# An attention, MLP and FFN block: another order of the front, values by half, middle parts cast by ScalarE

### What does this kernel compute?

```python
xn = layernorm(x)                                  # x: (4, 512, 128)
h = layernorm(xn) * g1 + b1
q, k, v = split(h @ Wqkv_a + bqkv_a)               # 16 heads of 8
s = q @ k.T / sqrt(8), masked to the last 128 keys
attn = (softmax(s) @ v) @ Wp_a + bp_a
q, k, v = split(h @ Wqkv_s + bqkv_s)
q = elu(q / sqrt(8)) + 1.0001;  k = elu(k) + 1.0001
ssm = (causal q k.T v / (causal q sum(k) + 1e-6)) @ Wo_s + bo_s
x1 = xn + (attn + ssm) @ Wo + bo
mlp = gelu((layernorm(x1) * gm + bm) @ W1 + b1m) @ W2 + b2m
out = x + x1 + mlp + fp8_fake_quant(xn) @ fp8_fake_quant(ffn_w).T + ffn_b
```

### Which lines change?

The token statistics and reciprocal root of batch 0 come ahead of VectorE's constants; the roots of the later batches are cut in three pieces between score tiles. Two of the stacks' spare rows come from a memset of the whole stack instead of DMA. TensorE makes nine matmuls of ones early. The late weight work moves from steps -4 and -2 to steps 1, 3 and 5, its rows arrive as columns by DMA, and two of its matmul groups go. The values of the window half and of the linear half are projected into one PSUM tile each; the window half is copied by ScalarE without its bias, which is folded into the mixing bias. The middle parts are cast by ScalarE instead of GpSimd. The projections of later batches come one step earlier, values two later.

```diff
-    PREP = {"xT": 0, KA: 1, QA: 2, QS: 4, KS: 6, "v0": 7, "v1": 8, "kT": 10, "kv": 11}
+    PREP = {"xT": -1, KA: 0, QA: 1, QS: 3, KS: 4, "v0": 9, "v1": 10, "kT": 11, "kv": 12}
...
-    V0_AT, V1_AT, KT_AT, KV_AT = -7, -6, -5, -4
-    LATE_COLS_AT, LATE_MIX_AT, LATE_B1_AT = -4, -2, -2
-    XH_AT = {1: -3, 2: 1, 3: 15}
-    XN_AT = {0: 2, 1: 5, 2: 19, 3: 33}
+    KT_AT, KV_AT = -6, -3
+    LATE_COLS_AT, LATE_MIX_AT, LATE_B1_AT = 1, 3, 5
+    XH_AT = {1: -3, 2: 9, 3: 23}
+    XN_AT = {0: 2, 1: 6, 2: 20, 3: 34}
+    RESIDUAL_0_AT = 6
 
...
-    STATS_AT = [b * NT + MIX_AT + 2 for b in range(B - 1)]
+    STATS_AT = [b * NT + MIX_AT + 6 for b in range(B - 2)] + [(B - 2) * NT + MIX_AT + 2]
...
-                for z in range(2):
-                    dst = m[:, z * P:(z + 1) * P]
-                    nc.tensor.matmul(dst, b1b, w_raw[:, z, 2 * P:3 * P], start=True, stop=False)
-                    ins = nc.tensor.matmul(dst, ones[0:1, :], qkv_row[z][:, 2 * P:3 * P], start=False, stop=True)
-                ins.then_inc(misc_full, 1)
+                nc.tensor.matmul(m[:, 0:P], w_raw[:, 0, 2 * P:3 * P], b1b, start=True, stop=False)
+                nc.tensor.matmul(m[:, 0:P], qkv_row[0][:, 2 * P:3 * P], ones[0:1, :], start=False, stop=True)
+                nc.tensor.matmul(m[:, P:2 * P], b1b, w_raw[:, 1, 2 * P:3 * P], start=True, stop=False)
+                nc.tensor.matmul(m[:, P:2 * P], ones[0:1, :], qkv_row[1][:, 2 * P:3 * P], start=False, stop=True)\
+                    .then_inc(misc_full, 1)
 
             def late_columns():
                 pe.wait_ge(late_loaded, LATE_ALL)
                 m = open_misc("late_cols")
                 for k in range(2):
                     nc.tensor.transpose(m[:, k * P:(k + 1) * P], wp[:, k, :], ident[:, :])
-                nc.tensor.matmul(m[:, 256:257], gm_row, ones[0:1, 0:1], start=True, stop=True)
-                nc.tensor.matmul(m[:, 257:258], bm_row, ones[0:1, 0:1], start=True, stop=True)
-                nc.tensor.matmul(m[:, 258:259], bp_row, ones[0:1, 0:1], start=True, stop=False)
-                nc.tensor.matmul(m[:, 258:259], bos_row, ones[0:1, 0:1], start=False, stop=True).then_inc(misc_full, 1)
+                wait_misc_drained(pe, "v_bias")
+                nc.tensor.matmul(m[:, 2 * P:3 * P], wp[:, 0, :], bv_b, start=True, stop=True).then_inc(misc_full, 1)
 
             def late_mix():
                 wait_misc_drained(pe, "late_cols")
-                pe.wait_ge(late_cols_set, 1)
                 m = open_misc("late_mix")
                 for k in range(2):
                     nc.tensor.matmul(m[:, k * P:(k + 1) * P], wpT[:, k, :], wo, start=True, stop=True)
                 nc.tensor.matmul(m[:, 256:384], bsum_b, wo, start=True, stop=False)
-                nc.tensor.matmul(m[:, 256:384], ones[0:1, :], bo_row, start=False, stop=True)
-                nc.tensor.matmul(m[:, 384:512], ones[0:1, :], b2m_row, start=True, stop=False)
-                nc.tensor.matmul(m[:, 384:512], ones[0:1, :], ffnb_row, start=False, stop=True).then_inc(misc_full, 1)
+                nc.tensor.matmul(m[:, 256:384], ones[0:1, :], bo_row, start=False, stop=True).then_inc(misc_full, 1)
 
             def late_b1():
+                pe.wait_ge(mlp_loaded, MLP_ALL)
                 m = open_misc("late_b1")
                 for k in range(FC):
-                    nc.tensor.matmul(m[:, k:k + 1], w1[:, k * P:(k + 1) * P], cols2[:, 1:2], start=True, stop=False)
-                    ins = nc.tensor.matmul(m[:, k:k + 1], b1m_row[:, k * P:(k + 1) * P], ones[0:1, 0:1],
-                                           start=False, stop=True)
+                    ins = nc.tensor.matmul(m[:, k:k + 1], w1[:, k * P:(k + 1) * P], cols2[:, 1:2],
+                                           start=True, stop=True)
                 ins.then_inc(misc_full, 1)
...
 
             pe.wait_ge(rows_loaded, 16 * 4)
-            pe.wait_ge(fill_set, 3)
+            pe.wait_ge(fill_set, 1)
             nc.tensor.matmul(sc[0][:, 0:1], g1_row, ones[0:1, 0:1], start=True, stop=True)
             nc.tensor.matmul(sc[0][:, 1:2], b1_row, ones[0:1, 0:1], start=True, stop=True).then_inc(pre_full, 1)
+
+            for _ in range(9):
+                nc.tensor.matmul(sc[1][:, 0:P], ones[:, :], ones[:, :], start=True, stop=True)
             pe.wait_ge(cols_ready, 2)
...
             pe.wait_ge(ident_ready, 1)
-            turn_tokens(0)
+            m = open_misc(("xT", 0))
+            for n in range(N):
+                pe.wait_ge(xh_chunk, n + 1)
+                ins = nc.tensor.transpose(m[:, n * C:(n + 1) * C], x1_all[:, 0, n, :], ident[:, :])
+            ins.then_inc(misc_full, 1)
             pe.wait_ge(w_ready, 1)
             project(0, KA)
             project(0, QA)
...
+            values(0, 1)
             pe.wait_ge(const_ready, 3)
             for s in range(-LEAD, END + 1):
                 if 0 <= s < NTILE:
                     for t in range(NLIN):
                         if s == b * NT + LIN_AT[t]:
                             lin_scores(b, t)
-                if s == V0_AT:
-                    pe.wait_ge(w_ready, 2)
-                    values(0, 0)
-                if s == V1_AT:
-                    values(0, 1)
                 if s == KT_AT:
                     turn_keys(0)
+                if s == KV_AT:
+                    key_values(0)
                 if s == LATE_COLS_AT:
                     late_columns()
-                if s == KV_AT:
-                    key_values(0)
                 if s == LATE_MIX_AT:
                     late_mix()
                 if s == LATE_B1_AT:
...
-            def spare(k):
-                for i in range(4):
-                    for r in range(6, 8):
-                        fill = ones16 if (i, r) == (KA, 6) else zeros16
-                        sp.dma_start(stacks[i][k][r::8, :, :], fill[:, :]).then_inc(spare_rows[k], 16)
-
-            sp.wait_ge(fill_set, 3)
-            spare(0)
+            def spare(k, i):
+                for r in range(6, 8):
+                    fill = ones16 if (i, r) == (KA, 6) else zeros16
+                    sp.dma_start(stacks[i][k][r::8, :, :], fill[:, :]).then_inc(spare_rows[k], 16)
+
             sp.dma_start(wp[:, 0, :], Wp_a).then_inc(late_loaded, 16)
             sp.dma_start(wp[:, 1, :], Wo_s).then_inc(late_loaded, 16)
             sp.dma_start(wo, Wo).then_inc(late_loaded, 16)
-            sp.dma_start(w1[:, :], W1).then_inc(late_loaded, 16)
-            sp.dma_start(w2[:, :, :], W2.rearrange("(k p) d -> p k d", p=P)).then_inc(late_loaded, 16)
-            sp.dma_start(wf[:, :], ffn_w).then_inc(late_loaded, 16)
+            sp.dma_start(bo_row, bo.rearrange("(a n) -> a n", a=1)).then_inc(late_loaded, 16)
+            sp.wait_ge(fill_set, 3)
+            spare(0, QS)
+            spare(0, KS)
+
+            for k in range(2):
+                sp.wait_ge(stack_cleared[k], 1)
 
...
-            spare(1)
+            spare(1, KA)
+            spare(1, QA)
             for b in range(B):
                 load_maxima(b * N + 1)
+                if b == 0:
+                    sp.dma_start(w1[:, :], W1).then_inc(mlp_loaded, 16)
+                    sp.dma_start(w2[:, :, :], W2.rearrange("(k p) d -> p k d", p=P)).then_inc(mlp_loaded, 16)
+                    sp.dma_start(wf[:, :], ffn_w).then_inc(mlp_loaded, 16)
                 if b + 1 < B:
                     window_stacks(b + 1)
                 else:
                     load_maxima(b * N + 2)
                 load_maxima(b * N + 3)
+                if b == 0:
+                    wait_misc_drained(sp, "late_mix")
+                    sp.wait_ge(b_out_set, 1)
+                    spare(1, QS)
+                    spare(1, KS)
                 if b + 1 < B:
                     linear_stacks(b + 1, QS)
                     load_maxima((b + 1) * N)
...
-            pool.memset(zeros16[:, :], 0.0).then_inc(fill_set, 1)
-            pool.memset(ones16[:, :], 1.0).then_inc(fill_set, 1)
             step(pool.memset(ident[:, :], 0.0))
             pool.affine_select(out=ident[:, :], in_=ident[:, :], pattern=[[-1, P]], compare_op=ALU.not_equal,
                                fill=1.0, base=0, channel_multiplier=1).then_inc(ident_ready, 1)
+            pool.memset(stacks[KA][0][:, :, :].rearrange("p h t -> p (h t)").bitcast(F32), ONE_TWICE)\
+                .then_inc(stack_cleared[1], 1)
+            pool.memset(zeros16[:, :], 0.0).then_inc(fill_set, 1)
+            pool.memset(ones16[:, :], 1.0).then_inc(fill_set, 1)
             pool.memset(ident16[:, :], 0.0).then_inc(const_set, 1)
             pool.memset(mask_win[:, :, :], 0.0).then_inc(const_set, 1)
...
-            def split(b, i):
-                if i in (QA, KA):
-                    wait_misc_drained(pool, (i, b))
-                else:
-                    pool.wait_ge(rest_ready[i], b + 1)
-                pool.tensor_copy(parts[i][:, 1, :], rest[i][:, :]).then_inc(mid_ready[i], 1)
+            def low_part(b, i):
```

(200 more changed lines are left out.)

74 lines of the change are left out of this document (26 added, 48 removed).

### Where does the old version spend its time?

How to read it: one execution, slowest core, us unless ns; L and a number is a source line. 1 busy time by engine, 2 the same in 40 slices (tenths; PEclk the granted TensorE clock), 3 DMA queues, 4 the chain that set the end, 5 groups by cost and what they waited for, 6 DMA issues and landing times.

```text
span 289.9 us, 8370 instructions
## 1 busy us (share of the span) xinstructions
PE 231.5 (80%) x3207; PEld 156.5 (54%) x3207; DVE 194.1 (67%) x860; ACT 169.8 (59%) x295; POOL 154.1 (53%) x201
## 2 busy tenths in 40 slices
PE   1677679888989968965998798289788959999875
PEld 1434377455656545643764465157556646578644
DVE  5967933387976365798464579987874998855330
ACT  5673253799866768762557677227646748722440
POOL 6050500669698767554676754646847566530350
PEclk9996765599999999995899999759979979999999
DMA  5975460043232025022301512122000040010111
GB/s 165 211 211 141 131 181 1 5 120 103 59 105 67 14 65 160 4 61 68 97 6 44 153 35 60 54 57 60 5 3 6 17 132 2 2 36 2 37 36 36
DMA packets 25407, 19.94 MB, mean 69 GB/s; under 512 B 3340, under 2 KB 25239, under 8 KB 25368
## 3 DMA queue, kind: packets, MB, share of 16 engines
q1 hardware_dynamic: 25344, 19.41, 25.4%
q10 hardware_dynamic: 24, 0.01, 0.0%
HBM read 3.29 MB, written 1.05 MB: 15 GB/s over the span
## 4 chain that ended last, share of the span: by engine, by line
PE 53%; DVE 27%; ACT 11%; issue 7%; DMA 0%; ACTq 0%; DVEq 0%
DVE masked_s L1348 8%; PE acc L473 5%; PE acc L633 5%; PE misc L348 5%; PE sc L613 5%; ACT pe_ring L1021 5%; PE acc L498 4%; PE sc L435 4%; PE acc L488 3%; PE sc L417 3%; PE sc L452 3%; PE misc L374 3%; ACT pl_ring L1028 2%; DVE v L1303 2%; PE misc L507 2%
## 5 line engine op out<-in xcount | busy, mean ns | idle before, releaser
L1348 DVE CUSTOM_DVE_ANT_0 masked_s<-sc,mask_band 128x192 bf16<-128x192 f32 x192 | 56.9, 352 | 29.0 <-PE sc L417 28.5
L1021 ACT ACTIVATE pe_ring<-sc 128x1024 f32<-128x1024 f32 x56 | 57.1, 1020 | 14.2 <-PE sc L435 13.8
L882 POOL TENSOR_SCALAR_AFFINE_SELECT pe_ring<-pe_ring 128x512 f32<-128x512 f32 x48 | 31.3, 652 | 50.2 <-ACT pe_ring L1021 50.2
L1028 ACT ACTIVATE pl_ring<-sc 128x1024 f32<-128x1024 f32 x32 | 32.8, 1025 | 15.1 <-PE sc L452 15.1
L890 POOL TENSOR_SCALAR_AFFINE_SELECT pl_ring<-pl_ring 128x1024 f32<-128x1024 f32 x32 | 35.6, 1111 | 8.3 <-ACT pl_ring L1028 8.1
L473 PE MATMUL acc<-pe_ring,v 128*32 128x128 f32 x896 | 37.8, 289 | 0.0
L884 POOL TENSOR_SCALAR_AFFINE_SELECT pe_ring<-pe_ring 128x512 f32<-128x512 f32 x48 | 32.7, 682 | 0.0
L435 PE MATMUL sc<-stack 64*128 64x128 bf16 x448 | 23.6, 228 | 4.3 <-DVE maxc L1348 3.8
L473 PEld LDWEIGHTS acc<-pe_ring,v 128*32 128x32 f32 x896 | 21.9, 112 | 8.9 <-issue 2.0
L435 PEld LDWEIGHTS sc<-stack 64*128 64x128 bf16 x448 | 13.5, 98 | 20.0 <-issue 15.2
L858 POOL CAST parts<-rest 128x512 bf16<-128x512 f32 x16 | 10.6, 662 | 22.6 <-DVE rest L1262 11.9
(11 more groups left out here) (197 smaller groups left out, 471.9 us busy)
## 6 DMA issues: line engine op xcount, KB each, us to landing
stack<-parts SPq DMA_DIRECT2D x96, 128.0 KB, 2.5
stack<-zeros SPq DMA_DIRECT2D x14, 128.0 KB, 3.8
rest<-L_attn_x SPq DMA_DIRECT2D x4, 256.0 KB, 3.7
out<-phi_q SPq DMA_DIRECT2D x4, 256.0 KB, 2.3
xn_all<-L_attn_x SPq DMA_DIRECT2D x3, 256.0 KB, 4.0
w<-L_attn_W SPq DMA_DIRECT2D x2, 256.0 KB
xn_all<-L_attn_x SPq DMA_DIRECT2D x4, 64.0 KB, 1.9
stack<-ones SPq DMA_DIRECT2D x2, 128.0 KB, 3.7
```

Of the source, the lines that this page charges most:

```text
L882: pool.affine_select(out=prev, in_=prev, pattern=[[0, 4], [-1, C]], compare_op=ALU.is_gt, fill=0.0, base=0, channel_multiplier=1)
L1021: nc.scalar.activation(dst, src, ACT.Exp).then_inc(sc_free(use), 1)
L1028: nc.scalar.activation(pl_ring[:, lt % RL, :], sc_of(use)[:, :], ACT.Copy).then_inc(sc_free(use), 1)
L1348: ins = nc.vector.tensor_tensor_reduce(out=masked_s[:, g % 2, o:o + w], in0=sc_of(use)[:, o:o + w], in1=mask, scale=1.0, scalar=2 * NEG, o ...
```

### How long did it take before?

| | before |
|---|---|
| median of 3 runs | 295.37 us (293.79 to 296.25) |
| profiled execution | 291.72 us, span 289.9 us |
| TensorE busy | 231.5 us (80%) |
| VectorE busy | 194.1 us (67%) |
| ScalarE busy | 169.8 us (59%) |
| GpSimd busy | 154.1 us (53%) |
| chain that ended last | TensorE 53%, VectorE 27%, ScalarE 11%, issue 7% |

### Faster or slower?

New time over old: 1.016, so slower.

| | before | after |
|---|---|---|
| median | 294.58 us (4 runs) | 300.28 us (4 runs, 296.8 to 304.67) |
| ratio | | 1.016, 95% interval 1.0085 to 1.0236 |
| profiled execution | 291.72 us, span 289.9 us | 300.25 us, span 298.2 us |

A forecast was written before the change was run, and what follows sets the result against it. The front was taken as a chain of waits, the loop as bound mostly by TensorE's order of work; 295.4 - 6 + 3 + 1 - 2 = 291.4 us, range 285 to 297.

The forecast's parts named there:

- Tile 0 about 6 us earlier: Front: up to 14 us removed from the waits, but VectorE and ScalarE work remains, so tile 0 about 6 us earlier.
- Given back: half of the late work, 3 us: Loop: half of the moved late work lands on TensorE where it is 86% busy, adding 3 us.
- ScalarE 1 us in all: Three later blocks: added casts and values copy, about 3.3 us a block, mostly fit ScalarE's idle time; 1 us added.
- 2 us gained by a denser front raising the clock: Front: denser work may raise TensorE's 0.67 clock, gaining 2 us.
- The stated way to end slower: Scores wait for ScalarE, 2 us a block over four; late work eats the front's gain: 299 us; slower given 0.18.

The follow-up runs named there:

- the first pair: The changed kernel, 1.016 of the time before, and the changed kernel with the late work put back ahead of tile 0, 0.9978.
- all three parts undone: Changed kernel with late work ahead of tile 0, the loop's steps as before and casts of batches 1 to 3 on GpSimd: 0.9756 of the time before.

### Why was the prediction wrong?

The kernel was predicted at 291.4 us, within 285 to 297, and took 300.28 us: 1.6% slower than before, where 1.4% faster was forecast. The slowdown has two causes, and runs that undo them show both. The first is ScalarE's casts of the middle bf16 parts of batches 1 to 3, placed ahead of a tile's exponentials, together with the new order of the loop's steps: the pair costs 2.3 to 2.9% (with the late weight work ahead of tile 0 in all three kernels, 0.9978 of the time before with both, 0.9755 with the old order, 0.9715 with the casts on GpSimd). The second is the late weight work moved into the loop, which costs 1.2 to 1.8% over four pairs of kernels that differ in it alone (1.016 with it in the loop and 0.9978 with it ahead of tile 0, all else as changed). Against them stands the rest of the change, 2.4% faster by itself (0.9756).

- **"Tile 0 about 6 us earlier": right in size, in part for another reason.** It started 5.2 us earlier in the first profile and 7.2 in the second. The statistics came first (batch 0's roots began at 5.81 us for 7.56), and the 3.6 us block of roots left the chain of waits; in the trace with only the late work left in the loop, some 1.4 us of root pieces still stood on it. The place of the late work mattered little: with it put back ahead of tile 0, tile 0 started at 43.6 us in the mean of four traces (42.8 to 45.3), against 42.7 us in the mean of six with it in the loop (41.3 to 45.2). The move bought about 1 us. Its length mattered more. The forecast counted 8.6 us of late matmuls as moved; before, they took 8.4 us of the chain, and in their new form, put back ahead of tile 0, 3.3 us, for the most part since the MLP bias now takes eight matmuls in 1.05 us where it took sixteen in eight pieces of 0.51 us. And with them gone from there TensorE waited in the same place for VectorE's maxima, as this row of the changed kernel shows:

```profile
43.76 0.24 PE L532 MATMUL misc<-ident,c_parts 128*64 128x128 bf16 x1 [1.93 <-DVE c_parts L1422]
```

- **"Given back: half of the late work, 3 us": too small, and priced as busy time.** Half of the 8.6 us that it names would be 4.3 us, not 3; the matmuls themselves are 3.3 us. Steps 0 to 5 took 20.4 to 22.8 us in the six traces with the late work in the loop and 15.5 to 17.5 us in the four with it ahead of tile 0. For the whole kernel, 1.2 to 1.8% is 3.5 to 5.3 us. What the move costs beyond its matmuls is hand-overs (waits of 0.69 and 1.57 us in one step) and, in some traces, a lower clock (0.71 over these steps for 1.00 in the first pair, but 0.71 too with all three parts undone).
- **"ScalarE 1 us in all": the term that failed most.** ScalarE's 11.8 us of idle time in 50 us was read as room. With the old order the casts did cost nothing (0.9755 against 0.9756 with all three parts undone). With the new order they cost 2.7 to 2.8%, some 8 us (0.9978 against 0.9715, 1.016 against 0.9883). There the cast of the linear queries falls into step 8, in front of exponentials that TensorE waits for; it waited 1.53 us for 1.02, and steps 5 to 14 took 34.07 us for 31.08. Putting the casts behind the exponentials on the same engine took the whole kernel from 1.016 to 0.9995.
- **The new order of the loop had no term at all.** Projections come earlier, values and normalisations later. Alone this costs nothing (0.9715), so no sum of single costs would have found the loss.
- **"2 us gained by a denser front raising the clock": not found.** Up to tile 0 the granted clock is given as 0.81 before and 0.81 in the second trace of the changed kernel. By the first eight projection matmuls, which took 5.7 us before and 7.5 and 4.0 us in the two traces of the changed kernel, it differs from trace to trace. It was 0.71 over steps 0 to 5 (0.76 before) and 0.90 over steps 5 to 14 (1.00 before). Whether the late matmuls would have kept it up is not shown: with them ahead of tile 0 the clock over steps 0 to 5 was 1.00, 1.00, 0.80 and 0.71 in four traces.
- **The stated way to end slower** named ScalarE standing in the scores' way and the late work eating the gain, with 299 us, close to what was measured in the number only. It had the place wrong: not 2 us in each of four blocks. The first batch loses 12.6 us; steps 14 to 42 took 108.6 us, less than the 110.0 before, and the rest 86.7 for 84.4. That last 2.2 us comes with the new order, which trades between batches: 86.7 to 88.0 us there in the six traces that have it against 82.5 to 83.9 in the four with the order put back, after 106.4 to 108.8 against 108.6 to 111.0 us in steps 14 to 42. Nor did it say that the casts cost only together with the order. The ten row loads that it names do hold ScalarE in the front: they are issued from 29.23 to 36.03 us in the changed kernel, the zeroing of values behind them starts after 5.75 us without work, and they stand on the chain to tile 0 in all four traces with the late work ahead of it. No run moves them, so their price is open.

```profile
36.08 0.91 ACT L989 ACTIVATE v<-zeros 128x848 f32<-128x848 bf16 x1 [5.75 <-issue]
```

The Trainium skill, "TensorE: Matmul & The Clock Gate", section "What's actually happening", says that the throttled state is TensorE's default and that activity releases it. The traces agree in part: in the kernel before, the first four projection matmuls took 3.75 us and the next four 1.98 us, but in the changed kernel the next four still took 3.78 us. By the Trainium skill, "Perfetto Trace Analysis", section "Tensor Engine Instruction (MATMUL, LD_WEIGHTS)", ScalarE takes its instructions strictly in order. The traces agree here: with casts and new order together and the late work ahead of tile 0, the exponentials started at 70.02 us, only once the cast of 69.50 us was through, though TensorE's wait needed nothing of that cast.

Open stays what the casts cost beyond their place: moving them behind the exponentials gave back 1.6%, taking them off ScalarE 2.8%, and the two intervals (0.9959 to 1.0031, 0.9795 to 0.9971) just touch. Also open is the split of the late work's cost between waits and clock, and between its matmuls and its loads; no run holds one of them fixed. Traces with the same late work start tile 0 up to 4 us apart (41.3 to 45.2 us), so a single trace does not settle a term of that size, and the ratios carry the verdicts.

### What carries over to other kernels?

Idle time of a side engine is not room for an instruction that stands in its queue ahead of what the main engine waits for: put added work behind the instruction that frees the buffer. Work moved out of a front is a gain only as far as the front's end moves with it; where another engine holds the end, the work filled idle time there, and can cost more where it goes (here about 1 us gained at tile 0, and 3.5 to 5.3 us lost in all). Making it shorter counted for more than moving it. And undo the parts of a composite change one by one and in pairs: here two parts that cost nothing alone cost over 2% together.

### What was not expected of the hardware?

A wait of 1.53 us on TensorE (with one of 0.77 us ahead of it) was followed by 6.8 us at half clock within the next 11 us, while 1.02 us in the same place was not. In the changed kernel's second trace a wait of 1.59 us there was followed by transposes at full clock (0.66 us) and by half clock a microsecond later. Yet the length of one wait does not decide it: in the kernel with GpSimd's casts a wait of 1.53 us stood at another place of the same batch, and what followed took its usual time:

```profile
73.98 0.41 PE L526 MATMUL misc<-ident,nat 128*128 128x128 f32 x2 [1.53 <-ACT c_cols L1062]
74.33 0.40 PE L445 MATMUL sc<-stack 64*128 64x128 bf16 x8
```

That the longer wait of step 8 lowered the clock is thus likely and not shown. What followed cost far more than the half microsecond by which it was longer: over 12 us around it TensorE was busy 10.56 us for 135 matmuls at a clock of 0.72:

```profile
71.40:83.60 12.20, 10.56 (x135) 7.26 (x131) 4.35 (x20) 7.11 (x13) 8.15 (x10) 0.72 0.58 157
```

against 8.02 us for 137 at 1.00 in the kernel with GpSimd's casts:

```profile
68.50:78.30 9.80, 8.02 (x137) 5.65 (x131) 5.26 (x22) 6.51 (x12) 9.15 (x12) 1.00 0.59 160
```

And the clock column is not to be trusted early in a trace. The changed kernel's slices stand at full clock from the start, but its first and second four projection matmuls took 3.75 and 3.78 us, where four of the same shape took 1.98 us from 15.15 us on with GpSimd's casts. The duration of a known instruction tells the clock better:

```profile
12.80 3.75 PE L359 MATMUL misc<-xT,w_cols 128*128 128x512 f32 x4 [0.78 <-ACT xT L999]
18.24 3.78 PE L359 MATMUL misc<-xT,w_cols 128*128 128x512 f32 x4
```
```profile
15.15 1.98 PE L359 MATMUL misc<-xT,w_cols 128*128 128x512 f32 x4
```
